# Turning the normalised tokens by one DMA a batch instead of four TensorE transposes

## The chip, the cores and the metric

The kernel runs on one core of a Trainium2 chip. The metric is device time in microseconds (us), the median of the runs shown. A profiled execution gives the trace; its rows are quoted below.

## The reference: what is computed

For 16 batches of 256 tokens with 256 features each, all in float32:

```
xn  = layernorm(x)                      # over the features
q   = xn @ Wq;  lat = xn @ Wkv (64 wide);  k = lat @ Wk;  v = lat @ Wv      # 16 heads of 16
attn = softmax(mask(q k^T / 4))         # window of 128 keys, or the first 16 keys; causal
out = x + (attn v) @ Wo + down( tanh-gelu(xn @ Wg^T) * (xn @ Wu^T) )        # MLP of 2048, 4-bit weights
```

The 4-bit weights with their block scales are decoded once. Every float32 operand of a product is split into two float16 pieces, a high and a low one, and a product is three float16 matmuls (high by high, high by low, low by high).

## The kernel before

**The slot.** One loop of 260 slots is written out for each engine; an engine runs through its own instructions in that order and waits on semaphores for the others. Slot n of TensorE is: scores of the first head that is due, the gate-and-up product of step n (`gate_up(n)`, 12 matmuls), the down product of step n-4 (6 matmuls), a part of attention if one is due, and then whatever else stands in the slot. A batch has 16 steps and 16 heads. From slot 32 on the batches follow each other, 16 steps each. The heads run on a slope of their own (`START`): 256 heads from slot 32 to 247, so one or two in a slot. Batch b's first head stands 14 slots after `LATENT[b]`: there its latent is computed, two and three slots later its queries, five later its keys, seven later its values. `LATENT` is 18, 31, 45, 58, 72, 85, 99, 112, 126, 139, 153, 166, 180, 193, 207, 220.

**Behind a head.** VectorE takes the maxima (`maximum`), ScalarE the exponentials and their high piece, GpSimd the low piece, SyncE (the queue that starts all DMAs) turns two heads at a time by one DMA transpose (`transpose_pair`, L297) in the slot after the odd head, and TensorE uses them in `attend` five slots after the fourth head. The next head's scores wait for the maxima of the one before. `transpose_sums` (L305) is a second DMA transpose, of a tile of 1,024 float16 columns (`r_pieces`, eight blocks of 128 by 128); a pair has twelve such blocks.

**Behind a step.** `gate_up(n)` writes one of three PSUM banks `gu`; ScalarE and VectorE make the gelu (`chain`) and the product `inter` from it, and `gate_up(n)` waits for `inter` of step n-3.

**The tokens.** `TOKENS[b]` is the slot T in which the normalised tokens of batch b are turned. VectorE's `stats` stands in slot T-4 and `moments` in T-3; GpSimd writes the two halves of `xn` in T-2 and T-1; TensorE turns them in T with four transposes against the identity (L929) into the PSUM bank `m`, which latent, queries, keys and values also use; ScalarE copies the high piece out of `m` in T+1 (`tokens_hi`, `xT_hi`), and VectorE writes the low piece in T+1 (`tokens_lo`, L644, `xT_lo`). Both are read by `latent(b)`, `queries(b)` and the gate-and-up products of batch b. There are three `xT` buffers. Batches 0, 1 and 2 have T of -1, 0 and 15.

Of the kernel before, what the change touches and what calls it, by code (L numbers as in the profile page):

```python
# [29 lines left out]
P = 128  # L30
B, S, D = 16, 256, 256
# [48 lines left out]

def token_slots():

    slots = [-1, 0, 15]
    for b in range(3, B):
        first = max(STEPS * (b - 2) + 2, slots[-1] + 2)
        slots.append(min(l + VALUES + 4 for l in LATENT if l + VALUES + 4 >= first))
    return slots


TOKENS = token_slots()  # L90
# [17 lines left out]
def last_step(b):  # L108

    return max(n for n in range(STEPS * B) if STEP[n][0] == b)  # L110


def layer(nc, x, wq, wkv, wk, wv, wo, packed, scales, out):
    ctx = ExitStack()
    with ctx:
        def sb(name, shape, dtype=F32):
            return ctx.enter_context(nc.sbuf_tensor(name, shape, dtype))
# [4 lines left out]
        def sem(name):  # L122
            return ctx.enter_context(nc.semaphore(name))
# [11 lines left out]
        zero = sb("zero", [P, 1])  # L135
        rstd = sb("rstd", [P, TT])
        xn = sb("xn", [P, TT, D])
        xT_hi = sb("xT_hi", [P, 3, KT, S], F16)
        xT_lo = sb("xT_lo", [P, 3, KT, S], F16)

        A_WQ, A_WKV, A_WK, A_WV, A_WO, A_END = 0, 512, 768, 1024, 1280, 1792
        aw = sb("aw", [P, A_END])
# [69 lines left out]
        x_loaded, res_loaded = [sem("x_loaded0"), sem("x_loaded1")], sem("res_loaded")  # L212
        bn_done, aggr_done, stats_ready = sem("bn_done"), sem("aggr_done"), sem("stats_ready")
        rstd_done, xn_ready = sem("rstd_done"), sem("xn_ready")
        x_transposed, x_hi_done, x_split = sem("x_transposed"), sem("x_hi_done"), sem("x_split")
        lat_done, lat_hi_done, lat_split = sem("lat_done"), sem("lat_hi_done"), sem("lat_split")
        q_done, q_hi_done, q_split = sem("q_done"), sem("q_hi_done"), sem("q_split")
# [28 lines left out]
        def _(sp):  # L246
# [53 lines left out]
            def transpose_sums(b):  # L300

                sp.wait_ge(widened, 2 * b + 2)
                if b > 0:
                    sp.wait_ge(spread_kept, b)
                sp.dma_start_transpose(rT[:, :, :].rearrange("p a (t s) -> p (a t) s", s=P),  # L305
                                       r_pieces[:, :, :, :, :].rearrange("p a t c d -> p (a t c d)")).then_inc(rT_loaded[b % 2], 16)

            def load_residual(b):
                if b > 0:
                    sp.wait_ge(ffn_done, b)  # L310
                sp.dma_start(x_res[:, :, :], x_tok[b]).then_inc(res_loaded, 16)
# [5 lines left out]
            def slot(n):  # L317
                for h in heads_of(n - 1):
                    if h % 2 == 1:
                        transpose_pair(h // 2)  # L320
                if n in (4, 7, 11):
                    load_chunk({4: 5, 7: 6, 11: 7}[n])
                for b in range(B):
                    if n == last_head(b) + 3:
                        transpose_sums(b)
                    if b > 1 and n == TOKENS[b - 2] + 2:
                        load_tokens(b)
                    if n == {0: 24, 1: 35, 2: 40}.get(b, STEPS * b + 5):
                        load_residual(b)
                    if n == LATENT[b] + QUERIES + 3:  # L330
                        store_queries(b)
                    if n == LATENT[b] + KEYS + 2:
                        store_keys(b)
                    if n == LATENT[b] + QUERIES + 5:
                        load_queries(b)
                    if n == LATENT[b] + KEYS + 4:
                        load_keys(b)
                    if b < B - 1 and n == last_head(b) + 13:
                        store_out(b)
# [27 lines left out]
        def _(pool):  # L367
# [5 lines left out]
            def norm_tokens(b, t):  # L373

                pool.wait_ge(rstd_done, b + 1)
                if b > 0:
                    pool.wait_ge(x_transposed, b)
                nc.gpsimd.tensor_scalar(xn[:, t, :], x_in[:, b % 2, t, :], nm[:, t:t + 1], rstd[:, t:t + 1],
                                        ALU.add, ALU.mult).then_inc(xn_ready, 1)

# [77 lines left out]
        def _(act):  # L458
# [9 lines left out]
                hi_piece(aw_hi[:, c0:c1], aw[:, c0:c1], UP, aw_hi_done)  # L468

            def tokens_hi(b):  # L470
                if b > 2:
                    act.wait_ge(gu_done, last_step(b - 3) + 1)
                    act.wait_ge(q_done, b - 2)
                act.wait_ge(x_transposed, b + 1)
                hi_piece(xT_hi[:, b % 3], m[:, :].rearrange("p (t s) -> p t s", t=KT), 1.0, x_hi_done)

# [130 lines left out]
        def _(dve):  # L607
# [65 lines left out]

            def tokens_lo(b):
                dve.wait_ge(x_hi_done, b + 1)
                lo_piece(xT_lo[:, b % 3], m[:, :].rearrange("p (t s) -> p t s", t=KT), xT_hi[:, b % 3], 1.0, x_split)

            def latent_lo(b):
# [211 lines left out]
        def _(pe):  # L890
# [16 lines left out]

            def m_free(n):

                for done, uses in ((x_split, used(TOKENS, n)), (lat_split, used(LATENT, n)), (q_split, used(LATENT, n - QUERIES)),  # L910
                                   (k_split, used(LATENT, n - KEYS)), (v_split, 2 * used(LATENT, n - VALUES))):
                    if uses > 0:
                        pe.wait_ge(done, uses)
# [10 lines left out]
            def transpose_tokens(b):  # L924
# [4 lines left out]
                        op = nc.tensor.transpose(m[:, S * t + P * tt:S * t + P * tt + P], xn[:, tt, t:D:KT], ident[:, :])  # L929
                op.then_inc(x_transposed, 1)  # L930

            def latent(b):
                if b == 0:
                    pe.wait_ge(aw_ready, 1)
                m_free(LATENT[b])
                product(m[:, 0:S], [p for t in range(KT) for p in
                                     pieces(aws(A_WKV + P * t, A_WKV + P * t + P), xT(b, t))]).then_inc(lat_done, 1)
# [38 lines left out]
            def gate_up(n):  # L976
                b, i = STEP[n]
                if i == 0:
                    pe.wait_ge(x_split, b + 1)
                if b < 2:  # L980
                    pe.wait_ge(w_hi_done, i // 2 + 1)
                if n > 2:
                    pe.wait_ge(inter_done, n - 2)
                cols = slice(P * (i % 2), P * (i % 2) + P)

                for which in (GATE, UPW):
                    product(gu[n % 3][:, S * which:S * which + S],
                            [(w_hi[:, i // 2, t, which, cols], x_piece) for t in range(KT) for x_piece in xT(b, t)],
                            begin=which == GATE, end=False, loose=True)
                if b < 2:  # L990
                    pe.wait_ge(w_ready, i // 2 + 1)
                for which in (GATE, UPW):
                    op = product(gu[n % 3][:, S * which:S * which + S],
                                 [(w_lo[:, i // 2, t, which, cols], xT(b, t)[0]) for t in range(KT)],
                                 begin=False, end=True, loose=True)
                op.then_inc(gu_done, 1)
# [61 lines left out]
            def slot(n):  # L1058
# [13 lines left out]
                if n < STEPS * B:  # L1072
                    attention_of(n)
                for b in range(B):
                    if b > 0 and n == TOKENS[b]:
                        transpose_tokens(b)
                    if n == LATENT[b]:
                        latent(b)
                    if n in (LATENT[b] + QUERIES, LATENT[b] + QUERIES + 1):
                        queries(b, n - LATENT[b] - QUERIES)  # L1080
                    if n == LATENT[b] + KEYS:
                        keys(b)
                    if n == LATENT[b] + VALUES:
                        values(b)
# [37 lines left out]
```

## Time and profile before

| | |
|---|---|
| median of 3 runs | 723.23 us (723.09 to 724.68) |
| the profiled execution | 722.26 us, its span 720.5 us |
| TensorE (PE) busy | 690.7 us, 96% |
| VectorE (DVE) busy | 628.1 us, 87% |
| ScalarE (ACT) busy | 585.4 us, 81% |
| GpSimd (POOL) busy | 479.9 us, 67% |
| 16 DMA engines, mean share | 69.9% |

The span runs from the first to the last instruction. PE is the matmuls and PEld the weight loads, which overlap them; matmuls are pipelined, so one of 274 ns follows another after about 109 ns, and the starts of PEld tell the pace. A slot takes some 2.8 us.

### The profile page before, as it was taken

What the parts mean: (1) busy time and instruction counts of PE and PEld (TensorE: products, weight loads), DVE (VectorE), ACT (ScalarE), POOL (GpSimd) and SP (SyncE); (2) the same over time, 40 slices, a digit from 0 to 9 for tenths busy, and PEclk for the clock granted to TensorE, in tenths of its full rate; (3) what the DMA queues carried; (4) which work ended last, traced back from release to release, by engine and by line L of the source; (5) the groups of instructions that cost most, each with busy time, mean ns of one, the idle gap of its engine ahead of it and who ended that gap; (6) DMA issues with size and microseconds to landing.
All of it is one profiled execution on the core that took longest, in us unless ns stands there. A gap on an engine that the chain in (4) does not pass through costs nothing.

```text
span 720.5 us, 21658 instructions
## 1 busy us (share of the span) xinstructions
PE 690.7 (96%) x7340; PEld 582.1 (81%) x7340; DVE 628.1 (87%) x2301; ACT 585.4 (81%) x1922; POOL 479.9 (67%) x621
## 2 busy tenths in 40 slices
PE   6889999999999999999999999999999999999997
PEld 3678888878887878788888888888888887878886
DVE  8997389889989898989898988898889989888986
ACT  4545499888889888989898889898898888888962
POOL 4284457676767667677676766767686767666763
PEclk9999999999999999999999999999999999999999
DMA  5611449696968796779788776978786868586660
GB/s 177 178 45 37 127 97 197 143 185 120 215 140 156 173 195 111 184 162 197 143 143 208 169 151 151 186 156 175 162 173 125 210 118 178 125 192 147 107 130 15
DMA packets 264073, 108.16 MB, mean 150 GB/s; under 512 B 220676, under 2 KB 258052, under 8 KB 263964
## 3 DMA queue, kind: packets, MB, share of 16 engines
q1 hardware_dynamic: 263964, 106.80, 69.9%
q8 instruction: 58, 0.95, 0.5%
q14 instruction: 51, 0.42, 0.2%
HBM read 31.27 MB, written 20.97 MB: 73 GB/s over the span
## 4 chain that ended last, share of the span: by engine, by line
PE 62%; DVE 17%; issue 8%; POOL 8%; DMA 2%; ACT 1%; SPq 1%; DVEq 0%; POOLq 0%; ACTq 0%
PE gu L894 29%; PE acc L894 14%; PE so L894 5%; PE m L894 4%; PE so L1027 4%; PE r_ps L894 4%; POOL p_pieces L394 4%; POOL i_lo L387 3%; DVE probs L768 3%; DVE chain L781 3%; DVE i_hi L801 2%; DVE chain L775 2%; DVE inter L794 2%; DMA rT<-r_pieces 2%; PE m L929 1%
## 5 line engine op out<-in xcount | busy, mean ns | idle before, releaser
L387 POOL TENSOR_TENSOR i_lo<-inter,i_hi 128x256 f16<-128x256 f32 x256 | 182.2, 712 | 222.6 <-DVE i_hi L801 181.7
L520 ACT ACTIVATE probs<-probs,nmax 128x128 f32<-128x128 f32 (+1 forms) x512 | 230.1, 450 | 65.1 <-DVE nmax L768 62.4
L894 PE MATMUL gu<-xT_hi,w_hi 128*128 128x256 f16 x1024 | 239.6, 274 | 8.3 <-DVE xT_lo L644 3.3
L894 PE MATMUL gu<-xT_lo,w_hi 128*128 128x256 f16 x1024 | 239.0, 274 | 0.0
L394 POOL TENSOR_TENSOR p_pieces<-probs,p_pieces 128x384 f16<-128x384 f32 x256 | 234.4, 919 | 4.0 <-ACT p_pieces L460 1.9
L768 DVE CUSTOM_DVE_ANT_0 probs<-so,mask 128x128 f32<-128x128 f32 (+1 forms) x512 | 176.9, 352 | 52.4 <-PE so L894 46.7
L894 PE MATMUL gu<-xT_hi,w_lo 128*128 128x256 f16 x1024 | 154.5, 274 | 0.0
L460 ACT ACTIVATE p_pieces<-probs 128x384 f16<-128x384 f32 x256 | 131.3, 513 | 3.6
L894 PE MATMUL acc<-w_hi,i_hi 128*128 128x256 f16 x480 | 130.9, 273 | 1.2 <-POOL i_lo L387 0.9
L894 PE MATMUL acc<-w_hi,i_lo 128*128 128x256 f16 x480 | 130.8, 273 | 0.0
L894 PE MATMUL acc<-w_lo,i_hi 128*128 128x256 f16 x480 | 130.8, 273 | 0.0
L894 PEld LDWEIGHTS gu<-xT_hi,w_hi 128*128 128x128 f16 x1024 | 100.4, 98 | 28.8 <-DVE inter L794 10.1
L894 PEld LDWEIGHTS gu<-xT_hi,w_lo 128*128 128x128 f16 x1024 | 100.6, 98 | 12.0
L894 PEld LDWEIGHTS gu<-xT_lo,w_hi 128*128 128x128 f16 x1024 | 100.6, 98 | 11.1
L794 DVE SCALAR_TENSOR_TENSOR inter<-chain,gu 128x256 f32<-128x256 f32 x256 | 105.2, 412 | 2.1 <-ACT chain L533 1.9
L520 ACT ACTIVATION_READ_ACCUMULATOR probs<-probs,nmax 128x1 f32 x512 | 96.3, 188 | 0.0
L775 DVE SCALAR_TENSOR_TENSOR chain<-chain,gu 128x256 f32<-128x256 f32 x224 | 93.1, 415 | 2.5 <-ACT chain L537 2.4
L801 DVE CAST i_hi<-inter 128x256 f16<-128x256 f32 x224 | 86.5, 386 | 9.4 <-PE acc L894 0.9
L542 ACT ACTIVATE chain<-chain 128x256 f32<-128x256 f32 x224 | 90.0, 402 | 4.7 <-DVE chain L775 4.5
L781 DVE SCALAR_TENSOR_TENSOR chain<-chain,gu 128x256 f32<-128x256 f32 x224 | 93.0, 415 | 0.5
L894 PE MATMUL so<-k_stack,q_stack 128*128 128x128 f16 (+1 forms) x512 | 84.8, 247 | 8.7 <-DVE nmax L768 8.2
L537 ACT ACTIVATE chain<-gu 128x256 f32<-128x256 f32 x224 | 81.4, 364 | 6.5 <-PE gu L894 6.4
(93 smaller groups left out, 950.6 us busy)
## 6 DMA issues: line engine op xcount, KB each, us to landing
q_rows<-q_pieces SPq DMA_DIRECT2D x16, 512.0 KB, 3.7
k_rows<-k_pieces SPq DMA_DIRECT2D x32, 256.0 KB, 3.0
q_stack<-q_rows SPq DMA_DIRECT2D x16, 512.0 KB, 4.6
k_stack<-k_rows SPq DMA_DIRECT2D x32, 256.0 KB, 4.2
x_in<-x SPq DMA_DIRECT2D x16, 256.0 KB, 3.3
x_res<-x SPq DMA_DIRECT2D x16, 256.0 KB, 4.3
out<-o_sb SPq DMA_DIRECT2D x15, 256.0 KB, 3.0
shared<-packed SPq DMA_DIRECT2D x8, 384.0 KB, 4.5
```

Source lines behind the costliest of these rows:

```text
L387: nc.gpsimd.tensor_tensor(i_lo[:, n % 4, :], inter[:, n % 3, :], i_hi[:, n % 4, :], ALU.subtract).then_inc(i_split, 1)
L394: nc.gpsimd.tensor_tensor(pair[:, 3 * P:], probs[:, h % PROBS, :], pair[:, 0:3 * P], ALU.subtract).then_inc(p_split, 1)
L460: nc.scalar.activation(dst, src, ACT.Copy, scale=scale).then_inc(done, 1)
L520: op = nc.scalar.activation(probs[:, h % PROBS, c0:c1], probs[:, h % PROBS, c0:c1], ACT.Exp, bias=nmax[:, h % 4, t:t + 1], scale=-1.0, acc ...
L537: nc.scalar.activation(chain[:, n % 3, :], gu[n % 3][:, 0:S], ACT.Square, scale=GELU_CUBE ** 0.5 * MLP_DOWN).then_inc(sq_done, 1)
L542: nc.scalar.activation(chain[:, n % 3, :], chain[:, n % 3, :], ACT.Tanh, scale=GELU_SLOPE * MLP_DOWN).then_inc(th_done, 1)
L768: nc.vector.tensor_tensor_reduce(out=probs[:, h % PROBS, c0:c1], in0=sc_ps[:, c0:c1], in1=mask[:, c0:c1], scale=-1.0 / HD ** 0.5, scalar=3 ...
L775: nc.vector.scalar_tensor_tensor(out=chain[:, n % 3, :], in0=chain[:, n % 3, :], scalar=1.0, in1=gu[n % 3][:, 0:S], op0=ALU.add, op1=ALU.m ...
L781: nc.vector.scalar_tensor_tensor(out=chain[:, n % 3, :], in0=chain[:, n % 3, :], scalar=1.0, in1=gu[n % 3][:, 0:S], op0=ALU.add, op1=ALU.m ...
L794: nc.vector.scalar_tensor_tensor(out=inter[:, n % 3, :], in0=chain[:, n % 3, :], scalar=scale, in1=gu[n % 3][:, S:2 * S], op0=ALU.mult, op ...
L801: nc.vector.tensor_copy(i_hi[:, n % 4, :], inter[:, n % 3, :]).then_inc(i_hi_done, 1)
L894: op = nc.tensor.matmul(out_, w, moving, start=begin and j == 0, stop=end and j == len(terms) - 1, skip_group_check=loose)
```

## The change

For batches 2 to 15 the four TensorE transposes go. ScalarE now takes the high piece and VectorE the low piece straight from `xn` in SBUF, both in token order, into a new tile `x_pieces` (1,024 float16 columns), and SyncE turns that tile by one DMA transpose into `xT_both`, which takes the place of `xT_hi` and `xT_lo`. The DMA stands in slot T+2, behind the pair transpose of that slot. TensorE waits for its landing (`xT_loaded`) ahead of `latent(b)` and of the first `gate_up` of the batch.

The slots T of batch 3 on are new. Before they were `LATENT`+11 of an earlier batch: 29, 42, 56, 69, 83, 110, 123, 137, 150, 164, 191, 204, 218. Now they are `LATENT`+9 of an earlier batch, at least four slots ahead of `LATENT[b]`: 40, 54, 67, 81, 94, 121, 135, 148, 162, 175, 189, 202, 216. `LATENT[b]` stands 18 slots behind T for batches 3 to 7, then in turn 5, 4, 5, 4, 5, 4, 5, 4 slots (batches 8 to 15).

```diff
 def token_slots():
-    slots = [-1, 0, 15]
-    for b in range(3, B):
-        first = max(STEPS * (b - 2) + 2, slots[-1] + 2)
-        slots.append(min(l + VALUES + 4 for l in LATENT if l + VALUES + 4 >= first))
-    return slots
+    return [-1, 0, 15] + [max(l + VALUES + 2 for l in LATENT if l + VALUES + 2 <= min(STEPS * b - 6, LATENT[b] - 4)) for b in range(3, B)]
...
+        x_pieces = sb("x_pieces", [P, 2, KT, TT, P], F16)
+        xT_both = sb("xT_both", [P, 3, 2, KT, S], F16)
+        xT_hi, xT_lo = xT_both[:, :, 0], xT_both[:, :, 1]
...
+            def transpose_tokens(b):
+
+                sp.wait_ge(x_split, b + 1)
+                if b > 2:
+                    sp.wait_ge(gu_done, last_step(b - 3) + 1)
+                    sp.wait_ge(q_done, b - 2)
+                sp.dma_start_transpose(xT_both[:, b % 3].rearrange("p a t (c s) -> p (a t c) s", c=TT),
+                                       x_pieces[:, :, :, :, :].rearrange("p a t c d -> p (a t c d)")).then_inc(xT_loaded[b % 2], 16)
...
+                    if b > 1 and n == TOKENS[b] + 2:
+                        transpose_tokens(b)
...
             def tokens_hi(b):
-                if b > 2:
-                    act.wait_ge(gu_done, last_step(b - 3) + 1)
-                    act.wait_ge(q_done, b - 2)
+                if b > 1:
+                    if b > 2:
+                        act.wait_ge(xT_loaded[(b - 1) % 2], 16 * ((b - 1) // 2))
+                    act.wait_ge(xn_ready, TT * (b + 1))
+                    hi_piece(x_pieces[:, 0], xn[:, :, :].rearrange("p c (d t) -> p t c d", t=KT), 1.0, x_hi_done)
+                    return
...
             def tokens_lo(b):
                 dve.wait_ge(x_hi_done, b + 1)
+                if b > 1:
+                    lo_piece(x_pieces[:, 1], xn[:, :, :].rearrange("p c (d t) -> p t c d", t=KT),
+                             x_pieces[:, 0], 1.0, x_split)
+                    return
...
+            def tokens_ready(b):
+                if b < 2:
+                    pe.wait_ge(x_split, b + 1)
+                else:
+                    pe.wait_ge(xT_loaded[b % 2], 16 * (b // 2))
+
             def latent(b):
+                tokens_ready(b)
...
-                    if b > 0 and n == TOKENS[b]:
+                    if b == 1 and n == TOKENS[b]:
                         transpose_tokens(b)
```

On TensorE, slot 137 before: the end of an `attend` (`v_pad`), the four transposes of batch 10, and the start of slot 138.

```order
L1027 MATMUL so<-shared,v_pad 32x256 x12
L1027 MATMUL so<-shared,v_pad 32x128 x12
L929 MATMUL m<-ident,xn 128x128 x4
L894 MATMUL so<-k_stack,q_stack 128x128
L894 MATMUL so<-k_stack,q_stack 128x256
```

The same place in the changed kernel (the lines have moved down by some twenty):

```order
L1055 MATMUL so<-shared,v_pad 32x256 x12
L1055 MATMUL so<-shared,v_pad 32x128 x12
L915 MATMUL so<-k_stack,q_stack 128x128
L915 MATMUL so<-k_stack,q_stack 128x256
L915 MATMUL gu0<-xT_both,w_hi 128x256 x8
```

Nothing stands any more between the `attend` and the scores of the next slot.

On VectorE, slot 138 before, with the low piece of batch 10 behind the sum of the finished batch (`o_sb`):

```order
L775 SCALAR_TENSOR_TENSOR chain<-chain,gu2 128x256
L794 SCALAR_TENSOR_TENSOR inter<-chain,gu1 128x256
L738 SCALAR_TENSOR_TENSOR o_sb<-r_ps,ffn 128x512
L644 SCALAR_TENSOR_TENSOR xT_lo<-m,xT_hi 128x512
L801 CAST i_hi<-inter 128x256
L768 ISA probs,nmax<-so,mask 128x128
```

In the changed kernel the nearest low piece is that of batch 9, in slot 136 (batch 10 has its own in slot 149):

```order
L796 SCALAR_TENSOR_TENSOR chain<-chain,gu0 128x256
L815 SCALAR_TENSOR_TENSOR inter<-chain,gu2 128x256
L661 SCALAR_TENSOR_TENSOR x_pieces<-xn,x_pieces 128x512
L822 CAST i_hi<-inter 128x256
L789 ISA probs,nmax<-so,mask 128x128
```

The instruction stands two slots earlier against the latent of the batch that is under way, one slot behind the low pieces of that batch's values instead of three.

On SyncE, slots 133 to 139 before:

```order
L279 DMA q_stack<-q_rows 128x4x512
L297 DMA_TRANSPOSE shared<-p_pieces 128x12x128
L288 DMA k_stack<-k_rows 64x4x512 x2
L297 DMA_TRANSPOSE shared<-p_pieces 128x12x128 x3
L315 DMA out<-o_sb 128x2x256
```

And the same stretch in the changed kernel:

```order
L279 DMA q_stack<-q_rows 128x4x512
L297 DMA_TRANSPOSE shared<-p_pieces 128x12x128
L288 DMA k_stack<-k_rows 64x4x512 x2
L297 DMA_TRANSPOSE shared<-p_pieces 128x12x128
L314 DMA_TRANSPOSE xT_both<-x_pieces 128x8x128
L250 DMA x_in<-x 128x2x256
```

Batch 9's DMA stands in slot 137, right behind the pair transpose of heads 122 and 123; the load of the tokens of batch 11 follows it.

## Rows read from the trace of the kernel before

**Rows 1.** The page: busy time of the engines, and the chain by engine.

```profile
PE 690.7 (96%) x7340; PEld 582.1 (81%) x7340; DVE 628.1 (87%) x2301; ACT 585.4 (81%) x1922; POOL 479.9 (67%) x621
...
PE 62%; DVE 17%; issue 8%; POOL 8%; DMA 2%; ACT 1%; SPq 1%; DVEq 0%; POOLq 0%; ACTq 0%
```

**Rows 2.** Chain at two token slots, batches 3 and 12: start, us, what.

```profile
84.98 0.48 PE m L929 x4
...
463.22 0.68 PE m L929 x4
```

**Rows 3.** Timeline of weight loads at batch 11's transposes: start, us, engine, line.

```profile
423.18 0.10 PEld L894 LDWEIGHTS r_ps<-aw_hi,o_lo 128*128 128x128 f16 x1
423.29 0.56 PEld L929 LDWEIGHTS m<-ident,xn 128*128 128x128 f32 x4
423.75 0.22 PEld L894 LDWEIGHTS so<-k_stack,q_stack 128*128 128x128 f16 x2
```

**Rows 4.** Waits, whole span: who, for whom, us in total, times, longest.

```profile
DVE probs L768 <- PE so L894: 46.7, 68, 3.0
...
PEld so L894 <- DVE nmax L768: 18.0, 41, 1.6
...
PEld gu L894 <- DVE inter L794: 10.1, 27, 0.6
...
ACT xT_hi L460 <- PE m L929: 7.6, 8, 3.1
...
PEld m L929 <- POOL xn L378: 3.0, 3, 1.4
```

**Rows 5.** VectorE's timeline, slot 138: its idle time, and the low piece.

```profile
387.90 0.29 DVE L768 CUSTOM_DVE_ANT_0 probs<-so,mask 128x128 f32<-128x128 f32 x1 [1.91 <-PE so L894]
...
390.06 0.68 DVE L644 SCALAR_TENSOR_TENSOR xT_lo<-m,xT_hi 128x512 f16<-128x512 f32 x1
```

**Rows 6.** Engines by stretch, slots 131 to 133, 134 to 136, then 138.

```profile
core 0: us, PE busy (x) PEld busy (x) DVE busy (x) ACT busy (x) POOL busy (x), PEclk, DMA share, GB/s
365.77:373.74 7.97, 7.86 (x92) 6.62 (x90) 7.97 (x31) 7.47 (x26) 3.98 (x6) 1.00 0.83 150
...
373.74:381.67 7.93, 7.81 (x90) 6.44 (x89) 7.90 (x36) 7.11 (x25) 6.84 (x9) 1.00 0.78 189
384.44:388.75 4.31, 4.31 (x58) 3.55 (x57) 2.40 (x13) 4.04 (x13) 3.42 (x5) 1.00 1.20 246
```

**Rows 7.** Ten-slot stretches, `LATENT`+4 to +13 of batches 5, 7, 9, 11, 13.

```profile
247.83:276.23 28.40, 27.45 (x304) 22.80 (x302) 24.84 (x96) 24.68 (x85) 18.93 (x25) 1.00 0.81 169
324.00:352.11 28.11, 27.74 (x308) 23.41 (x307) 26.62 (x104) 25.29 (x86) 20.09 (x27) 1.00 0.93 179
399.37:428.07 28.70, 27.74 (x308) 23.39 (x307) 26.43 (x104) 25.46 (x86) 20.10 (x27) 1.00 0.84 176
475.91:503.80 27.89, 27.03 (x304) 23.03 (x302) 24.32 (x96) 24.77 (x85) 19.13 (x25) 1.00 0.84 171
551.47:580.11 28.64, 27.62 (x308) 23.54 (x307) 25.90 (x103) 25.23 (x87) 19.70 (x27) 1.00 0.81 176
```

**Rows 8.** Groups by form: busy, mean ns of one, idle before.

```profile
L460 ACT ACTIVATE o_hi<-o_norm 128x512 f16<-128x512 f32 x16 | 9.9, 617 | 0.0
...
L460 ACT ACTIVATE xT_hi<-m 128x512 f16<-128x512 f32 x16 | 9.5, 596 | 7.9 <-PE m L929 7.6 <-issue 0.3
...
L644 DVE SCALAR_TENSOR_TENSOR aw_lo<-aw,aw_hi 128x512 f16<-128x512 f32 x2 | 1.4, 711 | 0.2 <-ACT aw_hi L460 0.2
```

**Rows 9.** SyncE's timeline: the pair of heads 122, 123.

```profile
385.43 1.44 SPq L297 DMA_TRANSPOSE shared<-p_pieces  x1
```

**Rows 10.** Weight loads' timeline: batch 9's latent begins.

```profile
391.55 0.10 PEld L894 LDWEIGHTS m<-xT_hi,aw_hi 128*128 128x128 f16 x1
```

**Rows 11.** Line 305 (16 transposes of sums): issue ns, and landing.

```profile
L305 SPq DMA_TRANSPOSE rT<-r_pieces x16: 1231/1579/1987, 133.4 to 699.2; - x16
...
DMA to landing us min/median/max: 3.0/3.8/5.3
```

**Rows 12.** Line 297 (128 transposes of pairs): landing.

```profile
DMA to landing us min/median/max: 3.6/3.7/6.9
```

More of the change, by code:

```diff
@@ L137, in layer @@
         xn = sb("xn", [P, TT, D])
-        xT_hi = sb("xT_hi", [P, 3, KT, S], F16)
-        xT_lo = sb("xT_lo", [P, 3, KT, S], F16)
+        x_pieces = sb("x_pieces", [P, 2, KT, TT, P], F16)
+        xT_both = sb("xT_both", [P, 3, 2, KT, S], F16)
+        xT_hi, xT_lo = xT_both[:, :, 0], xT_both[:, :, 1]
         A_WQ, A_WKV, A_WK, A_WV, A_WO, A_END = 0, 512, 768, 1024, 1280, 1792
@@ L214, in layer @@
         rstd_done, xn_ready = sem("rstd_done"), sem("xn_ready")
+        xT_loaded = [sem("xT_loaded0"), sem("xT_loaded1")]
         x_transposed, x_hi_done, x_split = sem("x_transposed"), sem("x_hi_done"), sem("x_split")
@@ L376, in norm_tokens @@
                 if b > 0:
-                    pool.wait_ge(x_transposed, b)
+                    if b < 3:
+                        pool.wait_ge(x_transposed, b)
+                    else:
+                        pool.wait_ge(x_split, b)
                 nc.gpsimd.tensor_scalar(xn[:, t, :], x_in[:, b % 2, t, :], nm[:, t:t + 1], rstd[:, t:t + 1],
@@ L908, in m_free @@
             def m_free(n):
-                for done, uses in ((x_split, used(TOKENS, n)), (lat_split, used(LATENT, n)), (q_split, used(LATENT, n - QUERIES)),
+                for done, uses in ((x_split, used(TOKENS[:2], n)), (lat_split, used(LATENT, n)), (q_split, used(LATENT, n - QUERIES)),
                                    (k_split, used(LATENT, n - KEYS)), (v_split, 2 * used(LATENT, n - VALUES))):
@@ L930, in transpose_tokens @@
                 op.then_inc(x_transposed, 1)
+            def tokens_ready(b):
+                if b < 2:
+                    pe.wait_ge(x_split, b + 1)
+                else:
+                    pe.wait_ge(xT_loaded[b % 2], 16 * (b // 2))
             def latent(b):
+                tokens_ready(b)
                 if b == 0:
@@ L978, in gate_up @@
                 if i == 0:
-                    pe.wait_ge(x_split, b + 1)
+                    tokens_ready(b)
                 if b < 2:
```

## The prediction

> **What bounds the kernel now.** I read the page first: TensorE is busy for 96% of the span, VectorE for 87%, and the chain that ended last lies on PE for 62%, on DVE for 17% and on POOL for 8% [rows 1]. So TensorE is the bound, but not alone. The chain then has to say whether the transposes lie on it. Of the fourteen blocks of four that the change takes away (batches 2 to 15) all fourteen do: five of the fourteen stand there with 0.48 us, one with 0.47, one with 0.75 and seven with 0.68, those that follow an `attend`; together 8.4 us (one of the 0.48 and one of the 0.68 in [rows 2]).
>
> The waits say how tightly the other engines follow. VectorE waits for TensorE's scores 68 times, 46.7 us in all; TensorE waits for VectorE's maxima 18.0 us and for `inter` 10.1 us [rows 4]. Each is ahead of the other in some slots, and where decides this case. The stretches of rows 6 show it for the batch cycle that begins with the latent of batch 8 in slot 126, and the idle time of VectorE by slot has the same pattern in the eleven cycles around it. In slots 131 to 136, `LATENT`+5 to +10, VectorE is full: 7.97 of 7.97 us and 7.90 of 7.93 us. In slot 138 (+12) it works 2.40 of 4.31 us, and TensorE 4.31 of 4.31 [rows 6]. The idle time of that slot is one wait of 1.91 us for the scores, which stand right behind the transposes [rows 5]. So the transposes are taken out of a place where only TensorE counts, and the work of ScalarE and VectorE goes from such a place, +12, to the end of the one where VectorE counts, +10.
>
> **The four transposes.** The weight loads tell the pace: the block begins at 423.29 us and the next instruction at 423.75, or 0.46 to 0.47 us for four [rows 3]. Fourteen of them are 6.6 us. The chain gives 8.4 us, since behind an `attend` the block stands with 0.68 [rows 2]; those extra 0.2 us may be the end of the `attend`, which stays. I take the middle, -7.5 us, and keep -6.6 and -8.4 as the ends.
>
> **The wait for the second half of xn.** In slot 15 TensorE stood 1.4 us for GpSimd, the longest of its three such waits [rows 4]. Now it goes on into slot 16, and the wait moves to ScalarE, which takes its input from `xn` itself. ScalarE and VectorE are then earlier only by the 0.7 to 0.8 us between `xn` and the end of the transposes. This is the decoding stage, where VectorE has the weights to do, so I take -0.7, with ends of 0 and -1.4. Elsewhere ScalarE's waits for the transposes, 7.6 us in 8 places with 3.1 in the first, which stays [rows 4], go too; it is not the bound, and I count nothing.
>
> **High and low piece from SBUF.** The trace does not show either with `xn` as the input. ScalarE's nearest are 617 ns from SBUF (`o_hi`) and 596 ns from PSUM (`xT_hi`); VectorE's are 711 ns from SBUF (`aw_lo`) and the 680 ns of the present one [rows 5, 8]. So each gets longer by 0.02 to 0.03 us. If the step of two elements in the read cost half as much again, that would be 0.3 us on each, 14 times 0.3, or 4 us of VectorE's time, of which only what falls in a full stretch counts. A gain is not excluded, but has no row. I take nothing.
>
> **The new places.** `stats` and `moments` go from +7 and +8 to +5 and +6: inside the stretch in which VectorE is full, so its backlog at the end of it is the same, or smaller by what idle time they fill. The low piece, 0.68 us, is new in it. At most it is paid whole, 12 x 0.68 = 8.2 us (batch 3 leaves the decoding stage, batch 2 stays); at least nothing, if TensorE is ahead by less than VectorE has room for. For a price between them the trace has a comparison. Rows 7 are five cycles of the same ten slots and eleven heads each. Those of batches 7, 9 and 13 hold a batch of token work (308 matmuls in the records), those of 5 and 11 none at all (304). They take 28.11, 28.70 and 28.64 us, mean 28.48, against 28.40 and 27.89, mean 28.15. So all the token work of a batch, the 0.5 us on TensorE and over 2 us on VectorE, costs 0.34 us, and 14 of them 4.8 us. The two without differ by 0.5 us, so this is rough; but it says that the saving stays below the 7.5 us that TensorE's own rows promise. I take 0.25 us a batch for the low piece in the full stretch, 3.0 us, which brings the sum near to this comparison.
>
> **The transpose by DMA.** SyncE's part is one issue of 1.58 us (1.23 to 1.99) each [rows 11]. Behind it in the queue stands the load of `x_in`, needed many slots later, and the next pair, which is hardly later, since its heads come more than an issue's time behind. What counts is the landing before the latent. The nearest row is the transpose of sums: also 1,024 columns, and 14 of the 16 stand right behind a pair, as this one does; 3.8 us from issue to landing, 3.0 to 5.3 [rows 11]. For batches 9, 11, 13 and 15 the latent comes four slots behind T. For batch 9: the pair is issued at 385.43 and takes the queue for 1.44 us [rows 9], so the token DMA starts at 386.9; the latent starts at 391.55 [rows 10], 4.6 us later. The transposes of batch 10, between the two, go, which leaves 4.0 us. Worked out in the same way batches 11, 13 and 15 have 4.4, 4.0 and 4.3 us. With 3.8 us the DMA lands just in time, with 3.0 well ahead, with 5.3 it is 1.1 to 1.3 us late, behind which everything on TensorE waits: the latent, and the next slot's scores and step. I take a quarter of a microsecond for each of the four, +1.0; ends 0 and +5. For batches 8, 10, 12 and 14 there is another slot, so some 2.8 us more, and no wait. The low piece itself is done in slot T+1, ahead of SyncE's turn. The DMA engines are busy for 0.81 to 0.93 in these stretches [rows 7]; pairs have several slots between landing and `attend`.
>
> **Sum.** -7.5 - 0.7 + 3.0 + 1.0 = -4.2 us, against the profiled execution's 722.26 us. The median of the runs is 1.0 us above it, so 723.2 - 4.2 = 719.0 us.
>
> **The rivals.**
>
> 1. *The saving comes whole.* VectorE takes the low piece without TensorE seeing it, because `stats` and `moments` stand earlier. For it: in slots 134 to 136 TensorE loses only 0.12 us though VectorE is full [rows 6]. Against it: rows 7. -7.5 - 0.7 + 1.0 = -7.2, so 716.0 us; with the ends of 8.4 and 1.4 and no wait, 713.4.
> 2. *VectorE takes it back.* TensorE's next scores wait for maxima that stand behind the low piece, and the whole 0.68 us is paid in most of the 12 cycles. For it: VectorE is full there and two heads often stand in the slot that follows. Between 0.55 and 0.68 us each, the sum is -0.6 to +1.0 us: no change, 722.6 to 724.2.
> 3. *The transposes land late: slower.* The place is `tokens_ready` ahead of the latent of batches 9, 11, 13 and 15. A landing of 6.9 us, as the slowest pair's [rows 12], would cost 2.8 us in four places and some 0.1 in four more: +12 in place of +1.0, so 723.2 + 6.8 = 730 us. It decides against the change from a landing of about 5.8 us on: the sum without this term is -5.2, and four waits of 1.7 us (5.8 less the 4.1 that there are on average) make +1.6, just past the bound of slower. Against it: sixteen out of sixteen landings of the like DMA are at most 5.3 us, and twelve blocks take no longer than eight (3.7 and 3.8) [rows 11, 12]. The Trainium skill's page "VectorE: DVE Perf Modes", section "Rules for kernel authors", speaks for this rival: transpose on TensorE where PSUM will do, and by DMA otherwise; its section on the three transpose paths gives 390 ns against 1309 ns for a 128 by 128 block. If eight blocks came one after the other at that price, the landing would take over 10 us, an estimate from that page, and the change would lose far more than rival 3 has it. By the landings of rows 11 and 12 blocks do not add up like that.
>
> **How the numbers follow.** Forecast 0.60, from 716.8 to 721.8 by its terms. Rival 1: 0.14. Rival 2: 0.16. Rival 3: 0.10. About 0.2% of 723 us, 1.45 us, is what a measurement can tell from no change. Faster is the forecast and rival 1, 0.74; no change is most of rival 2, 0.15; slower is rival 3 and a rest of rival 2, 0.11. For 8 in 10 the range takes in the better half of rival 1 down to 714.8, and rival 2 up to 723.4; rival 3 and the rest are left out.
>
> **What would show it.** No `m<-ident,xn` behind slot 0; 56 instructions less on PE, PE's busy time down by some 7 us and the span by 4. The wait of VectorE for scores in slot +12 stays or grows, since the low piece has left that slot. If the shift costs, TensorE's waits for maxima and for `inter` grow from 28 us by about 3; if they grow by 8, it is rival 2, if not at all, rival 1. Waits of TensorE for `xT_both`: up to four, each under 1.3 us; landings of 3.4 to 5 us. More than four, or one over 2 us, is rival 3. ScalarE's new high piece at some 0.62 us and VectorE's low piece at 0.7; if either is near 1 us, the third step is wrong.

## The result and the profile after

The changed kernel takes 725.3 us (median of 20 runs, 724.27 to 729.03), the kernel before beside it 723.12 us (20 runs). The ratio is 1.0036 (95% interval 1.0026 to 1.0046): slower by 2.2 us by the medians and by 2.6 us by the ratio. The forecast was 719.0 us and faster. The ratio is taken for the sums below, since every kernel has its own runs of the kernel before beside it; a thousandth is 0.72 us. It is not the quotient of the two medians, and the two can lie a microsecond apart.

The profiled execution of the changed kernel was one of its longest, 729.03 us with a span of 727.2 us. Its sums show what grew, and a little too much of it. Busy time and chain by engine, from the page:

```profile
PE 689.7 (95%) x7284; PEld 575.1 (79%) x7284; DVE 636.1 (87%) x2301; ACT 586.6 (81%) x1922; POOL 481.5 (66%) x621
...
PE 57%; DVE 24%; issue 10%; POOL 4%; ACT 3%; DMA 2%; DVEq 0%; SPq 0%; POOLq 0%; ACTq 0%
```

PE has 56 instructions less, as it should. But the chain has moved from PE (62% to 57%) to DVE (17% to 24%) [rows 1], and VectorE is busy 8 us longer with the same 2,301 instructions. The waits, whole span (who, for whom, us, times, longest):

```profile
DVE probs L789 <- PE so L915: 48.1, 72, 4.5
...
PEld so L915 <- DVE nmax L789: 25.5, 53, 1.6
...
PEld gu L915 <- DVE inter L815: 12.4, 29, 0.6
...
PEld m L915 <- DMA xT_both<-x_pieces: 3.7, 3, 2.1
```

TensorE waits for maxima 25.5 us instead of 18.0 and for `inter` 12.4 instead of 10.1 [rows 4]: 9.8 us more for VectorE. Three latents waited for the transpose by DMA, 3.7 us. Where the first of these waits lie is seen in the cycle of batch 8. These are the same slots as in [rows 6] (131 to 133, 134 to 136, and 138), from the changed kernel:

```profile
core 0: us, PE busy (x) PEld busy (x) DVE busy (x) ACT busy (x) POOL busy (x), PEclk, DMA share, GB/s
366.99:375.53 8.54, 8.10 (x92) 6.50 (x90) 8.54 (x33) 7.86 (x26) 3.98 (x6) 1.00 0.49 124
375.53:383.91 8.38, 7.93 (x90) 6.38 (x89) 8.14 (x32) 7.08 (x25) 7.51 (x10) 1.00 0.76 180
386.75:390.81 4.06, 3.83 (x54) 2.99 (x53) 2.72 (x14) 3.77 (x14) 3.15 (x5) 1.00 0.65 150
```

Slots 131 to 133 take 8.54 us instead of 7.97, and 134 to 136 take 8.38 instead of 7.93, with VectorE no longer full in the second three (8.14 of 8.38). Slot 138 takes 4.06 instead of 4.31 [rows 6]: there the saving is. One microsecond is lost for a quarter that is won. The loss is paid two slots behind the two operations that were moved: `stats` stands in slot 131 and is paid in slot 133, `moments` in slot 132 and is paid in slot 134. The changed kernel's VectorE (start, us, line, operation):

```profile
371.19 0.75 DVE L677 BATCH_NORM_STATS2 bn<-x_in 128x6 f32<-128x256 f32 x2
...
374.19 0.69 DVE L740 SCALAR_TENSOR_TENSOR o_norm<-so,spread 128x512 f32<-128x512 f32 x1
374.79 0.69 DVE L661 SCALAR_TENSOR_TENSOR k_pieces<-m,k_pieces 128x512 f16<-128x512 f32 x1
375.38 0.24 DVE L685 BATCH_NORM_AGGREGATE mv<-bn 128x2 f32<-128x6 f32 x2
375.66 0.17 DVE L688 TENSOR_SCALAR nm<-mv 128x2 f32<-128x2 f32 x1
375.74 0.16 DVE L689 TENSOR_SCALAR ve<-mv 128x2 f32<-128x2 f32 x1
375.81 0.28 DVE L822 CAST i_hi<-inter 128x256 f16<-128x256 f32 x1
...
377.74 1.24 DVE L822 CAST i_hi<-inter 128x256 f16<-128x256 f32 x1
```

The scaling of the attention of the batch before (`o_norm`), the low piece of the keys and now `moments` stand one behind the other before the next head's maxima. TensorE's waits in slots 133 and 134, by its weight loads (before the change there was one in the two slots, 0.34 us for `inter` in 134):

```profile
373.66 0.11 PEld L915 LDWEIGHTS so<-k_stack,q_stack 128*128 128x128 f16 x2 [0.16 <-DVE nmax L789]
374.33 0.77 PEld L915 LDWEIGHTS gu<-xT_both,w_hi 128*128 128x128 f16 x8 [0.55 <-DVE inter L815]
...
377.03 0.11 PEld L915 LDWEIGHTS so<-k_stack,q_stack 128*128 128x128 f16 x2 [0.41 <-DVE nmax L789]
377.69 0.77 PEld L915 LDWEIGHTS gu<-xT_both,w_hi 128*128 128x128 f16 x8 [0.55 <-DVE inter L815]
```

And the cast of 1.24 us lies beside GpSimd's low piece of the attention:

```profile
377.67 1.16 POOL L423 TENSOR_TENSOR o_lo<-o_norm,o_hi 128x512 f16<-128x512 f32 x1
```

In the kernel before the same pair (the first line is GpSimd's; `stats` is VectorE's instruction ahead of the cast):

```profile
375.38 1.16 POOL L409 TENSOR_TENSOR o_lo<-o_norm,o_hi 128x512 f16<-128x512 f32 x1
...
375.93 0.76 DVE L801 CAST i_hi<-inter 128x256 f16<-128x256 f32 x1
```

Most casts take 0.28 us. The Trainium skill's page "SBUF — State Buffer", section "Who interferes with whom", says that VectorE and GpSimd share one pair of SBUF ports and that the loser waits until it is free; the trace agrees, with 1.24 us for the cast beside an operation of 1.16. In both kernels the cast ends 0.15 us behind `o_lo`, whether it began 0.07 or 0.55 us behind the start of it. So the place that `stats` left gives nothing back: in its trace VectorE is 2.30 us later than in that of the kernel before at the `inter` ahead of this cast, and still 2.29 us at the maxima behind it.

### The profile page after: what moved, and what is told of

Its sections match the earlier page's. It is cut to its first block, busy times and chain, and to the rows that moved or that the text cites. A ratio compares the mean times of both kernels' runs of the same rounds, so it can differ in the third digit from the quotient of the medians.

```text
span 727.2 us, 21548 instructions
## 1 busy us (share of the span) xinstructions
PE 689.7 (95%) x7284; PEld 575.1 (79%) x7284; DVE 636.1 (87%) x2301; ACT 586.6 (81%) x1922; POOL 481.5 (66%) x621
## 4 chain that ended last, share of the span: by engine, by line
PE 57%; DVE 24%; issue 10%; POOL 4%; ACT 3%; DMA 2%; DVEq 0%; SPq 0%; POOLq 0%; ACTq 0%
PE gu L915 27%; PE acc L915 13%; PE so L915 5%; PE m L915 4%; DVE probs L789 4%; DVE chain L802 4%; PE so L1055 4%; DVE inter L815 3%; PE r_ps L915 3%; DVE chain L796 3%; DVE i_hi L822 2%; DMA xT_both<-x_pieces 2%; ACT probs L537 1%; POOL i_lo L401 1%; POOL xn L392 1%
## 5 line engine op out<-in xcount | busy, mean ns | idle before, releaser
L915 PE MATMUL gu<-xT_both,w_hi 128*128 128x256 f16 x2048 | 268.8, 275 | 10.2 <-DVE inter L815 6.8
L915 PEld LDWEIGHTS gu<-xT_both,w_hi 128*128 128x128 f16 x2048 | 197.1, 98 | 42.1 <-DVE inter L815 12.4
L915 PE MATMUL gu<-xT_both,w_lo 128*128 128x256 f16 x1024 | 155.0, 274 | 0.0
L915 PEld LDWEIGHTS gu<-xT_both,w_lo 128*128 128x128 f16 x1024 | 100.6, 98 | 12.6 <-DVE w_lo L666 0.5
L822 DVE CAST i_hi<-inter 128x256 f16<-128x256 f32 x224 | 90.8, 406 | 10.2 <-PE acc L915 0.5
L915 PEld LDWEIGHTS so<-k_stack,q_stack 128*128 128x128 f16 x512 | 41.5, 97 | 36.0 <-DVE nmax L789 25.5
L915 PEld LDWEIGHTS acc<-w_hi,i_hi 128*128 128x128 f16 x480 | 46.9, 98 | 8.1 <-POOL i_lo L401 2.1
```

The lines of the kernel that those rows point to most:

```text
L822: nc.vector.tensor_copy(i_hi[:, n % 4, :], inter[:, n % 3, :]).then_inc(i_hi_done, 1)
L915: op = nc.tensor.matmul(out_, w, moving, start=begin and j == 0, stop=end and j == len(terms) - 1, skip_group_check=loose)
```

## Experiments

Ten kernels were run, each beside the kernel before. All times are medians; the ratio is that to the kernel before. Three theories are named in the expectations: PLACE (the cost lies in the new places of the statistics), FORM (it lies in the pieces from SBUF and the additional DMAs themselves) and LANDING (the DMA lands too late for some latents).

Behind several runs stands one more measure: how long TensorE's weight loads stood idle in slots `LATENT`+7 and +8, the mean of the twelve cycles from slot 45 to 206. It is 0.25 and 0.39 us in the kernel before and 0.42 and 0.92 us in the changed one. Such waits can add up to more than the time that is lost.

### Statistics earlier, in the kernel before

Edit (kernel before, batches 4 to 15):

```diff
-                        if n == TOKENS[b] - 4:
+                        ahead = 2 if b > 3 else 0
+                        if n == TOKENS[b] - 4 - ahead:
                             stats(b)
-                        if n == TOKENS[b] - 3:
+                        if n == TOKENS[b] - 3 - ahead:
                             moments(b)
...
+                    ahead = 2 if b > 3 else 0
-                    if n == TOKENS[b] - 2:
+                    if n == TOKENS[b] - 2 - ahead:
                         inverse_deviation(b)
                         norm_tokens(b, 0)
-                    if n == TOKENS[b] - 1:
+                    if n == TOKENS[b] - 1 - ahead:
                         norm_tokens(b, 1)
```

> The kernel before, with its TensorE transposes and its token slots, in which only the statistics and the normalisation of batches 4 to 15 stand two slots earlier, where the change put them: stats at LATENT+5, moments at +6, the two halves of xn at +7 and +8 of the batch under way. The trace of the changed kernel has new waits of TensorE in slot +7 (0.41 us for maxima and 0.55 for inter, where before there was one of 0.34), ten times or so, and longer casts i_hi there (1.24 us). Theory PLACE, that this is the cost that the prediction put at nothing: 0.4 to 0.6 us in 12 batches, so 5 to 7 us slower than before, 728 to 730 us, with those waits in the trace. Rival FORM, that the cost lies in the DMA way itself (pieces read from SBUF, 14 more DMAs) or in the landing: no change, 723 us.

Measured: 729.1 us, ratio 1.0078 (1.0064 to 1.0093), 5.6 us slower. PLACE holds, without any DMA for the tokens; the idle time in +7 and +8 is 0.45 and 0.86 us. Slots 131 to 133 and 134 to 136 of this kernel:

```profile
367.26:375.81 8.55, 8.11 (x92) 6.50 (x91) 8.55 (x33) 7.85 (x26) 3.99 (x6) 1.00 0.79 137
375.81:384.19 8.38, 7.92 (x90) 6.38 (x89) 8.14 (x32) 6.78 (x24) 7.52 (x10) 1.00 0.78 181
```

They are the changed kernel's two stretches within 0.01 us, so all that these six slots lost is this move.

### The DMA, with the old places

Edit (changed kernel): T = `LATENT`+11 of the batch two before, so that `stats` is at +7, `moments` at +8 and the low piece at +12 again (two slots later for batch 15). These are the old places in a cycle, not in every batch the old slots: batches 3 to 7 have their tokens one cycle later than in the kernel before, batches 13 to 15 one earlier.

```diff
-    return [-1, 0, 15] + [max(l + VALUES + 2 for l in LATENT if l + VALUES + 2 <= min(STEPS * b - 6, LATENT[b] - 4)) for b in range(3, B)]
+    return [-1, 0, 15] + [max(LATENT[b - 2] + VALUES + 4, STEPS * (b - 2) - 2) for b in range(3, B)]
```

> The changed kernel with the DMA, but with the slots T at LATENT+11 of the batch two before (42, 56, 69, ... 191, 206), so that statistics and pieces stand against the latent where they stood before, and the landing has ten slots or more. PLACE and LANDING together predict the gain that was forecast for TensorE: 7 us less than the kernel before, 716 to 718 us, with no wait for xT_both at the latents. FORM: the cost stays with the DMA, 723 us or more.

Measured: 714.44 us, ratio 0.988 (0.9864 to 0.9895), 8.7 us faster than before and the fastest kernel of the case. FORM falls: the transpose by DMA brings what TensorE's rows said, and what cost in the changed kernel are the places around it and when it lands. The same three stretches:

```profile
361.56:369.55 7.99, 7.87 (x92) 6.63 (x90) 7.99 (x31) 7.48 (x26) 3.97 (x6) 1.00 0.60 149
369.55:377.48 7.93, 7.81 (x90) 6.44 (x89) 7.90 (x36) 7.09 (x25) 6.82 (x9) 1.00 0.82 187
380.27:384.00 3.73, 3.73 (x54) 2.99 (x52) 2.39 (x13) 3.49 (x12) 2.89 (x5) 1.00 0.83 188
```

The first two are as before the change to 0.02 us, and slot 138 takes 3.73 instead of 4.31 us [rows 6]: 0.58 us for one batch, between the 0.48 and 0.68 of the chain [rows 2]. The landings of the fourteen DMAs are much as in the changed kernel (3.2 to 5.5 us, median 4.1, against 3.2 to 5.2 and 4.0), but nothing waits for them.

### Moments one slot later

Edit (changed kernel): `moments` in T-2 instead of T-3 and GpSimd's two slots in T-1 and T, for batches 3 to 15.

```diff
-                        if n == TOKENS[b] - 3:
+                        if n == TOKENS[b] - (2 if b > 2 else 3):
                             moments(b)
```

> The changed kernel with moments and both halves of the normalisation one slot later for batches 3 to 15 (moments at LATENT+7 instead of +6, where the low piece of the keys and the scaling by the row sums stand; the reciprocal deviation on GpSimd at +8). PLACE: about half of the 5 to 7 us come back, 721 to 723 us. FORM and LANDING: as the changed kernel, 725 us.

Measured: 722.33 us, ratio 0.9991 (0.9975 to 1.0006). That is 3.0 us less than the changed kernel by the medians and 3.3 by the ratios, within what PLACE had said. The idle time in +8 falls from 0.92 to 0.45 us, that in +7 stays at 0.42. The three waits for the DMA are in its trace with the same 3.7 us.

### The token DMA ahead of the pair

Edit (changed kernel):

```diff
             def slot(n):
+                for b in range(3, B):
+                    if n == TOKENS[b] + 2:
+                        transpose_tokens(b)
                 for h in heads_of(n - 1):
...
-                    if b > 1 and n == TOKENS[b] + 2:
+                    if b == 2 and n == TOKENS[b] + 2:
```

> The changed kernel with the token DMA of batches 3 to 15 issued ahead of the pair transpose of its slot, which starts it 1.4 us earlier. The profiled changed kernel waited at the latents of batches 9, 11 and 15, 2.1, 0.8 and 0.8 us. LANDING: the waits are gone but for a remnant, and the spread of its times (724.3 to 729.0) shrinks; 2 to 3 us less than the changed kernel, 722 to 723.5 us. PLACE alone: the waits fall but the time stays within 1 us of the changed kernel's 725.3.

Measured: 724.08 us, ratio 1.0013 (1.0001 to 1.0025), 1.2 us less than the changed kernel by the medians and 1.7 by the ratios. No latent waits for the DMA in its profiled execution. Its times still spread from 723.36 to 727.05, so the expected narrowing came only in part, and the time stayed just above what LANDING had said. TensorE's waits for VectorE are untouched, 25.2 us for maxima and 12.1 for `inter`.

### VectorE's part of the move alone

Edit: the first of the two changes in the first experiment, without GpSimd's.

> The kernel before in which only VectorE's part is moved: stats at LATENT+5 and moments at +6, while GpSimd's reciprocal deviation and the halves of xn stay at +9 and +10. e1_stats_early, which moved GpSimd's too, took 5.7 us more than before. Theory PILE, that VectorE has too much in slots +5 and +6 (the widened row sums, the sum of the finished MLP, the scaling, the low piece of the keys): all of it shows, 728 to 729 us. Rival PORT, that the reciprocal deviation on GpSimd in slot +7 meets the cast i_hi on VectorE and stretches it to 1.24 us: the cost goes, 723 to 724 us, and the casts of 1.24 us in slot +7 too.

Measured: 727.57 us, ratio 1.0053 (1.0039 to 1.0067), 3.8 us slower than before, against 5.6 with GpSimd's part. So PILE has two thirds or more, just below what it had said. GpSimd's operations would have the rest, 1.8 us, which these runs hardly tell from nothing (1.5 us either way). PORT as it was put is wrong: the 1.24 us cast is still there though the reciprocal deviation is back in its place. It meets the `o_lo` of the same slot:

```profile
377.08 1.15 POOL L409 TENSOR_TENSOR o_lo<-o_norm,o_hi 128x512 f16<-128x512 f32 x1
...
377.14 1.24 DVE L801 CAST i_hi<-inter 128x256 f16<-128x256 f32 x1
```

The two stretches take 8.56 and 8.38 us, again the changed kernel's.

**What the casts show in all the traces.** Casts `i_hi` of more than 1.1 us are 4 in the kernel before, all beside `o_lo` where no `stats` stands at +7. They are 4 too with the old places, with `moments` one slot later and with the low piece alone at its new place, and 12 or 13 in the eight other kernels, the changed one among them. In all of these eight `stats` has left +7, to +4, +5 or +12, and no other operation of the token work stands in its place. So GpSimd has a part in this after all, through `o_lo`: it makes the place at +7 nearly free for `stats`, and worth nothing when `stats` goes. No kernel was run in which `o_lo` stands elsewhere, so how many of the microseconds this is stays open.

### The new places with an early landing

Edit (changed kernel): T = `LATENT`+9 of the batch two before (206 for batch 15, four slots further on in its cycle). Batches 3 to 7 had this already.

```diff
...
+    return [-1, 0, 15] + [max(LATENT[b - 2] + VALUES + 2, STEPS * (b - 2) - 2) for b in range(3, B)]
```

> The changed kernel with all its places in the cycle (+5 to +10), but each batch's tokens one cycle earlier, T = LATENT+9 of the batch two before (slot 206 for the last), so that the DMA has 18 slots before the latent. It parts the landing from the places. LANDING: the changed kernel less its waits at the latents, 722 to 723.5 us, and no wait for xT_both. If the places are all of it: 725 us. Against e2_early_slots (714.4 us) it gives the price of the places with the DMA, 5.7 us by e1_stats_early and the rest the low piece at +10.

Measured: 723.48 us, ratio 0.9996 (0.9985 to 1.0007), and no wait for `xT_both` in a latent. Against the changed kernel this is 1.8 us by the medians and 2.9 by the ratios for the landing. Against the kernel with the old places it is 8.4 us by the ratios for the places.

### The low piece alone at its new place

Edit (the kernel above): from batch 4 on the statistics go back to +7, +8 and +9, one cycle ahead, and the halves of `xn` stand at +11 and +12, so that only the pieces are early.

```diff
+                        from_ = LATENT[b - 3] if b > 3 else TOKENS[b] - 11
-                        if n == TOKENS[b] - 4:
+                        if n == from_ + 7:
                             stats(b)
-                        if n == TOKENS[b] - 3:
+                        if n == from_ + 8:
                             moments(b)
...
+                    from_ = LATENT[b - 3] if b > 3 else TOKENS[b] - 11
-                    if n == TOKENS[b] - 2:
+                    if n == from_ + 9:
                         inverse_deviation(b)
+                    if n == from_ + (11 if b > 3 else 9):
                         norm_tokens(b, 0)
-                    if n == TOKENS[b] - 1:
+                    if n == from_ + (12 if b > 3 else 10):
                         norm_tokens(b, 1)
```

> As e6_places_early_landing, with high and low piece and the DMA at +10 and +11 of the batch two before, but from batch 4 on stats, moments and the reciprocal deviation back at +7, +8 and +9 (of the batch three before) and the halves of xn at +11 and +12. Only the low piece and the high piece then stand elsewhere than in e2_early_slots. The prediction priced the low piece in the full stretch at 3.0 us: 717.4 us by it. If it is paid whole, 8 us: 722. If it costs nothing: 714.4 us.

Measured: 715.64 us, ratio 0.9883 (0.9864 to 0.9901). Against the old places that is 1.2 us by the medians and 0.2 by the ratios: the low piece in the full stretch costs little, not the 3.0 us of the prediction. Its slots 131 to 133, 134 to 136 and 138:

```profile
364.99:372.99 8.00, 7.88 (x92) 6.64 (x91) 8.00 (x31) 7.54 (x27) 4.22 (x6) 1.00 0.59 146
372.99:380.90 7.91, 7.79 (x90) 6.41 (x89) 7.88 (x36) 7.24 (x25) 6.70 (x9) 1.00 0.83 188
383.70:387.43 3.73, 3.73 (x54) 2.99 (x52) 2.39 (x13) 3.47 (x12) 3.33 (x5) 1.00 0.71 164
```

With the statistics back, the half microsecond in each of the two stretches is gone, and the saving in slot 138 stays.

### All of it where VectorE is idle

Edit (changed kernel): T = `LATENT`+16 of the batch two before, or 16b-6 where that is less.

```diff
...
+    return [-1, 0, 15] + [min(LATENT[b - 2] + 16, STEPS * b - 6) for b in range(3, B)]
```

> The changed kernel with T = LATENT+16 of the batch two before (from batch 5 on; 42 and 58 for batches 3 and 4), so that stats fall on +12, where VectorE still stands idle 0.9 us in e2_early_slots, moments on +13, GpSimd's part on +0 and +1 of the next cycle and the low piece on +3. TensorE's waits in slots +8 to +10 (0.4 us each) are behind stats and moments at +7 and +8. If VectorE's load there is their cause, another 3 to 6 us less than e2_early_slots, 708 to 711 us; if those waits come from elsewhere, 714 us.

Measured: 719.18 us, ratio 0.9937 (0.9922 to 0.9951). It is 4.1 us slower by the ratios than with the old places. The hoped-for gain did not come: VectorE's idle 0.9 us at +12 does not mean that work put there is free, and most of the idle time of TensorE's weight loads at +8 to +10 does not come from `stats` and `moments` (0.42, 0.44 and 0.29 us a cycle here on average, 0.40, 0.47 and 0.38 with the old places). What grew is slot +7, 0.39 us against 0.18.

### Which half of the statistics

Edit (kernel before): `stats` alone two slots earlier.

```diff
-                        if n == TOKENS[b] - 4:
+                        if n == TOKENS[b] - (6 if b > 3 else 4):
                             stats(b)
```

> The kernel before in which from batch 4 on stats alone stands two slots earlier (LATENT+5), while moments stays at +8 and GpSimd's part where it was. e5_dve_only_early, which moved moments to +6 too, took 4.3 us more than before, all of it in slots +7 and +8 by its trace. If stats at +5 (0.75 us for the two) is what piles up, 727 us again; if it is moments behind the scaling and the low piece of the keys in slot +6, 723 to 724 us.

Measured: 724.55 us, ratio 1.0023 (1.0009 to 1.0037), 1.7 us slower. It lies just above the 723 to 724 us of the expectation that blamed `moments` alone, and well below the 727 of the other. So of the 3.8 us of VectorE's part `stats` at +5 has 1.7, and `moments` at +6 by difference the other 2.1, neither alone. The traces part them by slot. The idle time of TensorE's weight loads in +7 and +8 is 0.25 and 0.39 us before, 0.51 and 0.43 with `stats` alone moved, and 0.50 and 0.86 with `moments` too: each is paid two slots further on.

### Stats in an idle slot ahead of the full stretch

Edit (the kernel with the DMA and the old places): `stats` in T-7, slot +4, from batch 4 on.

```diff
-                        if n == TOKENS[b] - 4:
+                        if n == TOKENS[b] - (7 if b > 3 else 4):
                             stats(b)
```

> e2_early_slots with stats from batch 4 on at LATENT+4 instead of +7 of the batch two before; VectorE stands idle there for 0.65 us a cycle and is full from +5 to +10. If free time anywhere ahead of the full stretch can be used, TensorE's waits at +8 to +10 get shorter and it takes 1 to 4 us less, 710 to 713 us. If only the slots +5 and +6 right behind it decide, whether their work comes later than before, it stays at 714 us or gets slower.

Measured: 716.92 us, ratio 0.9911 (0.9893 to 0.993), 2.2 us slower by the ratios than with `stats` at +7. Here free time on VectorE ahead of the stretch could not be filled for nothing; the second expectation holds.

## Why the prediction was wrong

By the ratios the change comes apart into four terms, each the difference of two kernels: the transposes by DMA at the old places -8.7 us (ratio 0.988); the low piece at +10, +0.2 (0.9883); statistics and GpSimd's part at +5 to +8, +8.2 (0.9996); the tokens of batches 8 to 15 4 or 5 slots ahead of the latent instead of 14 to 18, +2.9 (1.0036). The sum is +2.6. By the medians, each less that of its own kernel before, the four are -9.0, +1.4, +7.8 and +2.0, sum +2.2. Each ratio is known to about 0.0015, so each term to some 1.5 us: the low piece cannot be told from nothing, the others can.

**The step that failed** is that of the new places: "inside the stretch in which VectorE is full, so its backlog at the end of it is the same". It put `stats` and `moments` at nothing. They cost 5.6 us with GpSimd's part in the kernel before, 3.8 us of them VectorE's, and 8.2 us with the DMA. But TensorE does not wait only at the end. It follows VectorE at two slots' distance, through the maxima and through `inter`, and loses time where VectorE is latest on the way. `stats` at +5 makes it wait in +7, and `moments` at +6, behind `o_norm` and the low piece of the keys, in +8. Nor is the time won back at the places that were left. At +7 VectorE's cast stands beside `o_lo` and lasts until it ends, 1.24 us in place of 0.76, so that `stats` there had cost next to nothing; and in slots 134 to 136 VectorE is idle for 0.24 us (8.14 of 8.38). That the cost comes from the move is shown by the runs; the split between the peak and `o_lo` is read from traces and was not tested. Nor was it taken apart why the 8.2 us with the DMA are more than the 5.6 without. The two kernels behind the 8.2 also have the halves of `xn` at different slots, and each figure is uncertain by more than a microsecond.

**TensorE's term** was right: -7.5 and -0.7, measured -8.7 for both, with PE's busy time down from 690.7 to 683.2 us in that kernel. That the block stands on the chain in all fourteen batches was the reading that held. The comparison of cycles with and without token work [rows 7], which said 4.8 us and by which the sum was drawn up, misled: it compares cycles that differ in more than the token work by as much as it was to tell. One such difference is in the trace: in the two cycles without token work the cast beside `o_lo` takes 1.24 us (at 261.05 and 488.17), in the three with it 0.77. So most of what `stats` takes of VectorE's time does not show in the comparison.

**The low piece** was mis-sized, 3.0 us against 0.2 (1.2 by the medians). Rival 2, in which it takes everything back, was right about who takes the gain, VectorE through the maxima and `inter` (the waits grew by 9.8 us, past the 8 that were named as its sign), and wrong about the instruction.

**The landing** was mis-sized, 1.0 us against 1.8 to 2.9. The mechanism was right, and the waits came in three of the four batches that were named (9, 11 and 15), but both durations were too short. For batch 9 in the changed kernel (SyncE's timeline, then the latent's first weight load):

```profile
388.45 2.40 SPq L297 DMA_TRANSPOSE shared<-p_pieces  x1
390.95 1.88 SPq L314 DMA_TRANSPOSE xT_both<-x_pieces  x1
```

```profile
395.67 0.11 PEld L915 LDWEIGHTS m<-xT_both,aw_hi 128*128 128x128 f16 x2 [2.07 <-DMA xT_both<-x_pieces]
```

The pair held the queue for 2.40 us, not 1.44 [rows 9], and the token DMA landed 4.7 us after its issue, not 3.8. From the pair's issue to the latent there were 5.1 us where 7.1 were needed. The wait of 2.07 us is past the 2 us that the prediction gave as a sign of rival 3, yet rival 3 (a landing near 6.9 us) did not come: the longest of the fourteen was 5.2 us. The bound of 0 to 5 us held the measured value.

**The pieces from SBUF** were put at 0.02 to 0.03 us more. ScalarE's cost more than that, 663 ns against 596 [rows 8]. VectorE's, changed kernel and kernel with the old places:

```profile
L661 DVE SCALAR_TENSOR_TENSOR x_pieces<-xn,x_pieces 128x512 f16<-128x512 f32 x14 | 13.0, 927 | 1.2 <-ACT x_pieces L474 1.2
```

```profile
L661 DVE SCALAR_TENSOR_TENSOR x_pieces<-xn,x_pieces 128x512 f16<-128x512 f32 x14 | 10.0, 712 | 0.7 <-ACT x_pieces L474 0.7
```

At the old place it takes 0.68 to 0.70 us, as before, and the mean is raised by batch 2 alone, 1.09 us beside GpSimd's `i_lo`. At the new one it stands beside GpSimd's `p_pieces` for twelve of thirteen batches: five times it is stretched, to 0.98 to 1.36 us, and seven times only its first 0.15 us fall under it, and it takes 0.70. In the kernel with the low piece alone at its new place it was as long (972 ns) and cost nothing that the ratios can tell, so TensorE hardly sees this length.

## What to carry to other kernels

Where two engines are nearly level, work that is moved within a stretch must be priced slot by slot, by how late the engine is at each point where the other one waits for it. Neither the sum over the stretch nor idle time ahead of it was a guide here. Ask also what stands behind the place that is left: if the next instruction is held up there by a third engine, the place gives nothing back. A change that swaps an operation and moves its neighbours is two changes: with the DMA at the old places this one is 1.2% faster, and as it was made it is 0.36% slower. The transposes that stood on the chain of a full TensorE were worth giving to the DMA. With five slots or more between T and the latent nothing waited for the landing; with four, three of four latents did.

## What was not expected of the hardware

- SyncE's issue of a pair transpose takes 1.45 us in the median of the changed kernel, but 2.65 at most. At 383.82 and 388.45 us two of them take 2.26 and 2.40 us, one behind the load of `q_stack` and one behind those of `k_stack`, and what is queued behind starts that much later. The order alone does not explain it: in the kernel before the second pair stood behind the same loads and took 1.44 us [rows 9].
- The low piece with both inputs in SBUF is stretched beside GpSimd, from 0.68 to 1.36 us. An operation of the same form and size with one input in PSUM is not: `q_pieces` keeps 0.69 us at 253.28 us in the changed kernel, though `p_pieces` overlaps it for 0.47.
